# Post-norm recurrent layer and gated feed-forward on eight cores: another order for the tiles of the last quad

## The chip, the cores and the metric

The kernel runs on all 8 cores of one Trainium2 chip, each on its own half sequence, with no exchange between them. The time is that of the slowest core, in device microseconds (us). Engines are named as in the profile: PE is TensorE, DVE is VectorE, ACT is ScalarE, POOL is GpSimd, SP is SyncE.

## The reference

```python
lam = sigmoid(u @ Wl.T + bl);  Bu = u @ Wb.T          # u: (4, 4096, 1024), N = 256
h_t = lam_t * h_{t-1} + Bu_t                            # along the 4096 steps
x = layernorm(u + h @ Wc.T + u * Dp)
gate = x @ wg.T;  up = x @ wu.T                        # hidden size 3072, int weights / 127
y = (silu(gate) * up) @ wd.T
out = layernorm(x + y)
```

## The kernel before

Each core owns 2048 rows of 1024 columns. After the recurrent part the feed-forward part is done in two halves of the rows (m = 0, 1), each over 12 quads of 256 hidden columns, so there are 24 steps n = 0 to 23. Steps up to 21 use a seven-product scheme for 2x2 blocks of matrices; the change is in the last quad's tail, so in n = 22 and n = 23, whose down products are plain (`down_last`).

**One step n on PE** is 14 products s = 0 to 13, gate and up in turn (L476). A product is 8 matmuls into one PSUM bank. Between products PE makes tiles of the down product of earlier steps. A plain tile is 4 matmuls of 128x512 (L392) into one bank; tile i = 2 * tb + dh belongs to block of rows tb (0 to 7) and column half dh.

**The last step (n = 23).** In it PE makes the 16 plain tiles of step 22 ("d0" to "d15", following the tuple DL) and the 16 tiles of step 23 itself, two for each block of rows ("b0" to "b7", in `down_end`). Before the change the order on PE from product 11 on is: product 11, d8 to d11, product 12 (gate), d12 to d15, b0, b1, product 13 (up), b2 to b7. A tile waits until what its bank held has been read, and the first tile of b0 and of b4 wait too for the hidden operands: b0 for h_hi and h_lo of operand 2, b4 for those of operand 5, which come from product 13 by way of an addition (`chain_add`, L979), a multiplication (`mult`, L992), a cast on ACT (`hid_hi`, L694) and a subtraction (`hid_lo`, L1028).

**DVE** adds each d tile to the 128x512 half of its accumulator acc (`add_last`, by `add_to` at L1034) and each b pair, two banks at once, to the whole 128x1024 row block with the row sum (`add_pair`, L1089). **ACT** then squares the block with a sum (`var2`, L782) and takes the root (L786); DVE makes reciprocal and shift (`finish2`, L1098, L1100) and normalises the right half (L1103); ACT normalises the left half (`half2`, L793). SP, and for the very last half ACT's own queue (L805), store the halves.

All engines work through lists written out by hand, in order. ACT's list at the end is var2(0), hid_hi(5), var2(1), half2(0), var2(2), half2(1) and so on to half2(7). DVE's before the change is: ... add_pair(0), add_pair(1), finish2(0), chain_add(5), mult(3), hid_lo(5), add_pair(2), finish2(1), add_pair(3), finish2(2) and so on to finish2(7). Here chain_add(5) is the addition after product 13.

Of the kernel before, what the change touches and what calls it, by code (L numbers as in the profile page):

```python
# [20 lines left out]
NQ = HID // (2 * P)  # L21
# [3 lines left out]
OF = SCALE * SCALE * 2.0 ** 14  # L25

NS = 22
# [16 lines left out]

DF = (0, 0, 0, 0, 1, 1, 2, 1, 2, 2, 2, 1, 2, 2)

DL = (0, 0, 0, 0, 0, 0, 0, 0, 0, 4, 4, 4, 4, 0)

PB = (3, 0, 2, 1, 3, 0, 2, 1)


def made(n):
# [4 lines left out]
def tiles_of(n):  # L57

    if n < NS:
        return 28 * (n // 2 + 1)  # L60
    return 14 * NS + 16 * (n - NS + 1)


def build_nc():
# [102 lines left out]
    with contextlib.ExitStack() as ctx:  # L167
        E = ctx.enter_context
        pp = [E(nc.psum_tensor(f"pp{i}", [P, 1024], F32)) for i in range(4)]
# [75 lines left out]
        def _(e):  # L245
# [149 lines left out]
                        k += 1  # L395
                ins.then_inc(pe_dn, 1)

            def down_end(i0, i1):


                n = 2 * NQ - 1
                v = tiles_of(n - 1)
                for i in range(i0, i1):
                    tb, dh = divmod(i, 2)
                    if tb == 0:
                        e.wait_ge(dve_e, v - 3 + dh)
                    elif tb == 1:
                        if dh == 0:
                            e.wait_ge(act_g, 4 * n + 3)
                        else:  # L410
                            e.wait_ge(dve_m, 4 * n + 3)
                    elif tb == 2:
                        e.wait_ge(dve_e, v - 1 + dh)
                    elif tb == 3:
                        e.wait_ge(dve_c, 6 * n + 5 + dh)
                    else:
                        e.wait_ge(dve_e, v + 2 * (tb - 3))
                    down_last(n, i, 2 * PB[tb] + dh)

            di = 0  # L420
            for n in range(2 * NQ):
                dl = 0
                for s in range(14):
                    k, up = divmod(s, 2)
                    wi, xi = ORDER[k]
                    wt = (wu_o if up else wg_o)[n % 2]

                    if s < 2:
                        e.wait_ge((ld_up if up else ld_g)[n % 2], 16 * (n // 2 + 1))
                    if wi in (4, 5, 2, 6):  # L430
                        e.wait_ge(pool_s, 8 * n + 2 * (4, 5, 2, 6).index(wi) + up + 1)
                    if n == 0 and s == 0:
                        e.wait_ge(act_xh, 16)
                        e.wait_ge(dve_xl, 16)
                    if n == NQ and up == 0:
                        e.wait_ge(ld_x[xi], 32)

                    if k == 0:
                        if n == 0:
                            if up:  # L440
                                e.wait_ge(dve_scan, 15)
                            else:
                                e.wait_ge(act_sig, 15)
                        elif up:
                            e.wait_ge(dve_m, 4 * (n - 1) + 3)
                        else:
                            e.wait_ge(act_g, 4 * (n - 1) + 3)
                    if k == 1:
                        if n:
                            e.wait_ge(dve_c, 6 * (n - 1) + 5 + up)  # L450
                        elif up:
                            e.wait_ge(dve_scan, 16)
                        else:
                            e.wait_ge(act_sig, 16)
                    if k == 2:
                        e.wait_ge(act_s, 6 * n + 1 + up)
                    if k == 3:
                        if n:
                            e.wait_ge(dve_c, 6 * (n - 1) + 1 + up)
                            if n == 1:  # L460

                                e.wait_ge(act_b, 15)
                        else:
                            e.wait_ge(dve_r, 15)
                    if k == 4:
                        e.wait_ge(act_s, 6 * n + 3 + up)
                    if k == 5:
                        e.wait_ge(act_s, 6 * n + 5 + up)
                    if k == 6:
                        e.wait_ge(dve_c, 6 * n + 3 + up)  # L470
                    bk = BANK[k] + up
                    i = 0
                    for dc in range(4):
                        w = slice(wi * 512 + dc * P, wi * 512 + (dc + 1) * P)
                        for lo in (False, True):
                            ins = e.matmul(two(bank(bk)), wt[:, w], xmov(lo, xi, dc),  # L476
                                           start=(i == 0 and k in (0, 1, 3)),
                                           stop=(i == 7 and k in (3, 5, 6)), skip_group_check=True)
                            i += 1
                    ins.then_inc(pe_gu, 1)  # L480
                    if n == 0 and s == 1:
                        tr(2, 2, 2)
                        tr(2, 3, 3)
                    if n == 0 and s in (2, 3, 4, 5):
                        y_block(3, s - 2, 2 + s % 2)
                    if n == 0 and s in (12, 13):
                        tr(3, s - 12, 2 + s % 2)
                    if n == 1 and s in (0, 1):
                        tr(3, s + 2, 2 + s % 2)
                    if n >= 2:  # L490
                        for _ in range((DF if n == 2 else DN[n % 2])[s]):
                            down(di // 28, di % 28)
                            di += 1
                    if n == 2 * NQ - 1:
                        for _ in range(DL[s]):
                            if dl in (2, 3):

                                e.wait_ge(dve_c, 6 * n + dl - 1)
                            else:
                                e.wait_ge(dve_e, di + dl - (1 if dl < 2 else 3))  # L500
                            down_last(n - 1, dl, (6, 7, 4, 5)[dl % 4])
                            dl += 1
                        if s == 12:

                            down_end(0, 4)
            down_end(4, 16)

        @block.scalar
        def _(e):
# [266 lines left out]
                silu(n, 3)  # L776
            def var2(tb):
                i = 2 * (tb % 4) + tb // 4
                e.wait_ge(dve_e, tiles_of(2 * NQ - 2) + 2 * tb + 2)
                if tb:  # L780
                    e.wait_ge(act_v2, tb)
                e.activation(out=junk2, in_=acc[acc_of(1, i)], func=AF.Square,  # L782
                             bias=rsum2[:, tb:tb + 1], scale=-1024.0,
                             accum_out=vsum2[:, tb:tb + 1]).then_inc(act_v2, 1)
                e.wait_ge(act_v2, tb + 1)
                e.activation(out=sd2[:, tb:tb + 1], in_=vsum2[:, tb:tb + 1], func=AF.Sqrt,  # L786
                             bias=eps_sb[:, 0:1], scale=2.0 ** -30).then_inc(act_sd2, 1)
# [16 lines left out]
            a = acc_of(1, 7)  # L804
# [4 lines left out]
        def _(e):  # L809
# [242 lines left out]
            def add_last(n, i, bk):  # L1052
                tb, dh = divmod(i, 2)
                half, b = divmod(tb, 4)
                v = tiles_of(n - 1) + i + 1
                e.wait_ge(pe_dn, v)
                e.wait_ge(dve_e, last[1, half, b, dh])
                add_to(1, half, b, dh, bk)
                last[1, half, b, dh] = v
# [18 lines left out]
                    out=nm2[:, c], in0=mv2.rearrange("p (b v) -> p b v", v=2)[:, c, 0],  # L1078
                    scalar=-1.0, in1=rs2[:, c], op0=OP.mult, op1=OP.mult).then_inc(dve_nm2, 1)

            def add_pair(tb):

                half, b = divmod(tb, 4)
                i = 2 * b + half
                v = tiles_of(2 * NQ - 2) + 2 * tb + 2
                e.wait_ge(pe_dn, v)
                e.wait_ge(dve_e, max(last[1, half, b, 0], last[1, half, b, 1]))
                a = acc[acc_of(1, i)]
                e.scalar_tensor_tensor(out=a, in0=pp[PB[tb]][:, :], scalar=OF, in1=a,  # L1089
                                       op0=OP.mult, op1=OP.add,  # L1090
                                       accum_out=rsum2[:, tb:tb + 1]).then_inc(dve_e, 2)

# [14 lines left out]
            for n in range(2 * NQ):  # L1107
                dl = 0
                for s in range(14):
# [83 lines left out]
                    if n == 2 * NQ - 1:  # L1193
                        for _ in range(DL[s]):
                            add_last(n - 1, dl, (6, 7, 4, 5)[dl % 4])
                            dl += 1
                        if s == 12:
                            add_pair(0)
                            add_pair(1)
                            finish2(0)  # L1200

                    if n == NQ:
                        if s in (8, 10):
# [11 lines left out]
                        norm2(1)  # L1215
            n = 2 * NQ - 1
            mult(n, 3)
            hid_lo(n, 5)
            for tb in range(2, 8):
                add_pair(tb)  # L1220
                finish2(tb - 1)
            finish2(7)

        @block.gpsimd
# [268 lines left out]
```

## Time and profile before

| | |
|---|---|
| median of 3 runs | 1134.76 us (1134.18 to 1166.29) |
| the profiled execution's own time | 1136.11 us |
| its span on the slowest core (core 5) | 1134.6 us |
| spans of the eight cores | 1131.8 to 1134.6 us |
| busy share of the span: PE, DVE, ACT, POOL | 97%, 66%, 36%, 33% |
| chain that ended last: PE, DVE, ACT, issue | 91%, 3%, 2%, 2% |

The span runs from a core's first instruction to its last; the time of an execution has about 1.5 us around it. Busy shares are averages over stages with different limits; the change touches only the last 40 us, so the rows further down are from there.

### The profile page before, as it was taken

To read this page: it belongs to the slowest core of one execution; us is meant where nothing else is said; L and a number is where in the kernel's file an instruction comes from. 1 tells how busy PE (TensorE), PEld (TensorE's weight loads), DVE (VectorE), ACT (ScalarE), POOL (GpSimd) and SP (SyncE) were. 2 spreads that over 40 slices of the span, in tenths; PEclk is the share of its full clock that TensorE was granted. 3 is DMA by queue.
4 is the path that set the end of the run, shared out by engine and by line. 5 is a ranking of instruction groups with operands and counts; after the bars stand their busy time and mean duration, and the time that the engine had idled before them with its cause. 6 is when DMAs were issued, how large, how long until landed. Compare 5 with 4: busy or idle time off the path is not lost.

```text
span 1134.6 us, 17019 instructions; the slowest of 8 cores (1131.8 to 1134.6 us)
## 1 busy us (share of the span) xinstructions
PE 1105.1 (97%) x5150; PEld 504.7 (44%) x5150; DVE 749.4 (66%) x1074; ACT 409.4 (36%) x629; POOL 377.5 (33%) x360
## 2 busy tenths in 40 slices
PE   8999999998899999999999999999999999999994
PEld 3444455544344444444444444444444444444441
DVE  4535578968976566755667568875676666765466
ACT  5422676875322223222232223441323223222116
POOL 0000002335625543345334443355324552353000
PEclk9999999999999999999999999999999999999998
DMA  8933246567272343213331864663331233215004
GB/s 264 314 110 110 84 139 186 128 233 187 73 150 37 48 56 57 31 26 57 56 56 14 214 146 62 156 173 57 57 56 16 42 56 57 39 18 75 1 1 149
DMA packets 36136, 107.53 MB, mean 95 GB/s; under 512 B 3536, under 2 KB 10704, under 8 KB 35920
## 3 DMA queue, kind: packets, MB, share of 16 engines
q0 software_dynamic: 10368, 37.75, 22.7%
q1 hardware_dynamic: 25536, 68.43, 18.9%
q8 instruction: 45, 0.74, 0.3%
q14 instruction: 43, 0.35, 0.1%
q10 hardware_dynamic: 144, 0.26, 0.1%
HBM read 120.06 MB, written 24.12 MB: 127 GB/s over the span
## 4 chain that ended last, share of the span: by engine, by line
PE 91%; DVE 3%; ACT 2%; issue 2%; DMA 1%; SPq 0%; DVEq 0%; ACTq 0%
PE pp L476 48%; PE pp L370 23%; PE pp L251 13%; PE pp L284 4%; PE pp L392 1%; PE pp L320 1%; ACT junk L782 1%; DMA ut<-u_t 1%; PE pp L300 1%; DVE sg L992 1%; DVE h_lo L1028 1%; DVE acc L1034 0%; ACT rowu L552 0%; ACT acc L793 0%; DVE su L979 0%
## 5 line engine op out<-in xcount | busy, mean ns | idle before, releaser
L1034 DVE SCALAR_TENSOR_TENSOR acc<-pp,acc 128x512 f32<-128x512 f32 x324 | 218.9, 686 | 147.2 <-PE pp L370 141.1
L476 PE MATMUL pp<-x_hi,wg_o 128*128 128x512 f16 x672 | 254.7, 379 | 2.6 <-DVE sg L979 1.9
L476 PE MATMUL pp<-x_hi,wu_o 128*128 128x512 f16 x672 | 255.0, 380 | 1.9 <-DVE sg L992 1.0
L476 PE MATMUL pp<-x_lo,wu_o 128*128 128x512 bf16 x672 | 254.9, 379 | 0.0
L476 PE MATMUL pp<-x_lo,wg_o 128*128 128x512 bf16 x672 | 254.7, 379 | 0.0
L370 PE MATMUL pp<-wd_o,h_hi 128*128 128x512 f16 x616 | 233.9, 380 | 4.9 <-DVE acc L1034 4.9
L370 PE MATMUL pp<-wd_o,h_lo 128*128 128x512 f16 x616 | 234.0, 380 | 0.0
L1237 POOL DMA_DIRECT2D wg_o<-wg x24 | 13.9, 580 | 377.0 <-PE pp L476 199.5
L656 ACT COPY sg<-pp 128x512 f32<-128x512 f32 x72 | 42.0, 583 | 219.9 <-PE pp L476 219.9
L1254 POOL TENSOR_TENSOR wg_o<-wg_o 128x512 f16<-128x512 f16 x24 | 28.1, 1169 | 257.4 <-DMA wu_o<-wu 195.8
L476 PEld LDWEIGHTS pp<-x_hi,wg_o 128*128 128x128 f16 x672 | 65.7, 98 | 82.5 <-issue 4.1
L476 PEld LDWEIGHTS pp<-x_hi,wu_o 128*128 128x128 f16 x672 | 65.8, 98 | 81.9 <-issue 3.3
L476 PEld LDWEIGHTS pp<-x_lo,wu_o 128*128 128x128 f16 x672 | 65.8, 98 | 79.2 <-issue 0.6
L476 PEld LDWEIGHTS pp<-x_lo,wg_o 128*128 128x128 f16 x672 | 65.7, 98 | 78.5
L370 PEld LDWEIGHTS pp<-wd_o,h_hi 128*128 128x128 f16 x616 | 60.3, 98 | 81.7 <-issue 10.8
L694 ACT CAST h_hi<-sg 128x512 f16<-128x512 f32 x96 | 59.1, 616 | 93.5 <-DVE sg L992 83.0
L1028 DVE TENSOR_TENSOR h_lo<-sg,h_hi 128x512 bf16<-128x512 f32 x96 | 74.0, 772 | 27.7 <-ACT h_hi L694 27.0
L370 PEld LDWEIGHTS pp<-wd_o,h_lo 128*128 128x128 bf16 x616 | 60.3, 98 | 71.2 <-issue 0.3
L251 PE MATMUL pp<-u_hi,wlb_hi 128*128 128x512 bf16 x224 | 84.9, 379 | 0.0
L251 PE MATMUL pp<-u_lo,wlb_hi 128*128 128x512 bf16 x224 | 84.9, 379 | 0.0
L251 PE MATMUL pp<-u_hi,wlb_lo 128*128 128x512 bf16 x224 | 84.9, 379 | 0.0
L979 DVE TENSOR_TENSOR sg<-sg,pp 128x512 f32<-128x512 f32 x72 | 49.2, 684 | 43.9 <-PE pp L476 22.5
(141 smaller groups left out, 1413.9 us busy)
## 6 DMA issues: line engine op xcount, KB each, us to landing
ut<-u_t SPq DMA_DIRECT2D x28, 512.0 KB, 6.3
wg_o<-wg POOLq DMA_DIRECT2D x24, 512.0 KB, 6.9
wu_o<-wu POOLq DMA_DIRECT2D x24, 512.0 KB, 10.3
wd_o<-wd POOLq DMA_DIRECT2D x24, 512.0 KB, 12.5
acc<-x_s SPq DMA_DIRECT2D x16, 512.0 KB, 6.7
rows<-u_r SPq DMA_DIRECT2D x8, 512.0 KB, 7.5
x_s<-rows SPq DMA_DIRECT2D x8, 512.0 KB, 3.1
out<-acc SPq DMA_DIRECT2D x8, 512.0 KB, 5.6
```

The source lines that it names most:

```text
L251: ins = e.matmul(bank(c), wt[:, w], uu[g % 2][:, u], start=(k == 0), stop=(k == 23))
L284: ins = e.matmul(bank(2 * pair + dh), st[:, s], wt[:, w], start=(k == 0), stop=(k == 5))
L300: ins = e.transpose(pp[pair][:, dl * 512 + b * P:dl * 512 + (b + 1) * P], rows[t][b][:, (d0 + dl) * P:(d0 + dl + 1) * P], id32)
L370: ins = e.matmul(bank(6 + i % 2), ht[n % 3][:, op * 512 + b * P:op * 512 + (b + 1) * P], wd_o[n % 4][:, wb * 512:(wb + 1) * 512], start=(f ...
L476: ins = e.matmul(two(bank(bk)), wt[:, w], xmov(lo, xi, dc), start=(i == 0 and k in (0, 1, 3)), stop=(i == 7 and k in (3, 5, 6)), skip_grou ...
L656: e.copy(out=dst, in_=bank(bk)).then_inc(act_s, 1)
L694: e.copy(out=h_hi[n % 3][:, c], in_=src).then_inc(act_h, 1)
L979: e.tensor_tensor(out=dst, in0=dst, in1=bank((4, 5, 2, 3, 2, 3)[k]), op=OP.add).then_inc(dve_c, 1)
L1028: e.tensor_tensor(out=h_lo[n % 3][:, c], in0=src, in1=h_hi[n % 3][:, c], op=OP.subtract).then_inc(dve_l, 1)
L1034: e.scalar_tensor_tensor(out=a, in0=bank(bk), scalar=OF, in1=a, op0=OP.mult, op1=OP.add).then_inc(dve_e, 1)
L1237: e.dma_start(out=wg_o[n % 2][:, 0:2048], in_=wg_h[q, :, :]).then_inc(ld_g[n % 2], 16)
L1254: e.tensor_tensor(out=blk(w, 4), in0=blk(w, 2), in1=blk(w, 3), op=OP.add).then_inc(pool_s, 1)
```

## The change

On PE, d10 to d15 and the blocks swap places around product 13. The order from product 11 on becomes: product 11, d8, d9, product 12 (gate), b0, b1, product 13 (up), d10, d11, b2, b3, d12 to d15, b4, b5, b6, b7. The same tiles are made, with the same operands; the PSUM bank pairs are given out anew. DVE's list follows: add_pair(0), add_pair(1), chain_add(5), mult(3), adds of d10 and d11, finish2(0), hid_lo(5), add_pair(2), finish2(1), add_pair(3), finish2(2), adds of d12 to d15, add_pair(4), finish2(3) and on as before. ACT's and SP's lists keep their order; only the counts that ACT waits for are renumbered (`tile_at`).

```diff
-DL = (0, 0, 0, 0, 0, 0, 0, 0, 0, 4, 4, 4, 4, 0)
-
-PB = (3, 0, 2, 1, 3, 0, 2, 1)
+DL = (0, 0, 0, 0, 0, 0, 0, 0, 0, 4, 4, 2, 0, 0)
+
+END0 = (("b", 0, 2), ("b", 1, 0))
+END1 = (("d", 10, 3), ("b", 2, 1), ("b", 3, 2), ("d", 12, 0), ("d", 14, 3),
+        ("b", 4, 1), ("b", 5, 2), ("b", 6, 0), ("b", 7, 3))
+
+def tile_at(kind, i):
+    if kind == "d":
+        return i + (1 if i < 10 else 5 if i < 12 else 9)
+    return 2 * i + (12 if i < 2 else 14 if i < 4 else 18)
...
-            def down_end(i0, i1):
+            def down_end(steps):
                 n = 2 * NQ - 1
-                v = tiles_of(n - 1)
-                for i in range(i0, i1):
...
+                v = 14 * NS
+                for kind, i, pair in steps:
+                    for dh in range(2):
+                        if kind == "d":
+                            e.wait_ge(dve_e, v + {10: tile_at("d", 8 + dh), 12: tile_at("b", 1),
+                                                  14: tile_at("d", 10 + dh)}[i])
+                            down_last(n - 1, i + dh, 2 * pair + dh)
+                            continue
+                        if i == 0:
+                            e.wait_ge(dve_e, v + tile_at("d", 6 + dh))
+                        elif i == 1 and dh == 0:
                             e.wait_ge(act_g, 4 * n + 3)
+                        elif i == 1:
+                            e.wait_ge(dve_m, 4 * n + 3)
+                        elif i == 2:
+                            e.wait_ge(dve_c, 6 * n + 5 + dh)
+                        elif i < 6:
+                            e.wait_ge(dve_e, v + tile_at("b", {3: 0, 4: 2, 5: 3}[i]))
                         else:
...
+                            e.wait_ge(dve_e, v + tile_at("d", {6: 12, 7: 14}[i] + dh))
+                        down_last(n, 2 * i + dh, 2 * pair + dh)
...
-                            down_end(0, 4)
-            down_end(4, 16)
+                            down_end(END0)
+            down_end(END1)
...
                         if s == 12:
-                            add_pair(0)
-                            add_pair(1)
-                            finish2(0)
+                            for _, tb, pair in END0:
+                                add_pair(tb, pair)
...
             mult(n, 3)
-            hid_lo(n, 5)
-            for tb in range(2, 8):
-                add_pair(tb)
-                finish2(tb - 1)
+            for kind, i, pair in END1:
+                if kind == "d":
+                    for dh in range(2):
+                        add_last(n - 1, i + dh, 2 * pair + dh)
+                    if i == 10:
+                        finish2(0)
+                        hid_lo(n, 5)
+                else:
+                    add_pair(i, pair)
+                    finish2(i - 1)
             finish2(7)
```

## Rows read from the trace of the kernel before

**Rows 1.** The page, its first part: busy time, share of span, instructions.
```profile
PE 1105.1 (97%) x5150; PEld 504.7 (44%) x5150; DVE 749.4 (66%) x1074; ACT 409.4 (36%) x629; POOL 377.5 (33%) x360
```
**Rows 2.** Spans of the cores and granted TensorE clock, slowest and fastest core.
```profile
core 2: 1131.8 us, clock 0.997
...
core 5: 1134.6 us, clock 0.995
```
**Rows 3.** Chain that ended last, core 5: start us, us, what.
```profile
1111.79 0.70 DVE sg L992
...
1113.15 1.25 ACT junk L782 x2
...
1126.80 1.23 ACT junk L782 x2
```
**Rows 4.** Timeline of ACT: start us, us, instruction, [idle before, releaser].
```profile
1096.08 0.62 ACT L694 CAST h_hi<-sg 128x512 f16<-128x512 f32 x1 [4.87 <-PE pp L392]
...
1107.00 1.15 ACT L782 ACTIVATE junk<-acc,rsum 128x1024 bf16<-128x1024 f32 x1 [5.10 <-DVE acc L1089]
...
1109.62 0.29 ACT L786 ACTIVATE sd<-vsum,eps_sb 128x1 f32<-128x1 f32 x1
1112.63 0.62 ACT L694 CAST h_hi<-sg 128x512 f16<-128x512 f32 x1 [2.72 <-DVE sg L992]
...
1120.13 1.13 ACT L782 ACTIVATE junk<-acc,rsum 128x1024 bf16<-128x1024 f32 x1
...
1128.32 1.53 ACT L793 ACTIVATE acc<-acc,nm,rs 128x512 f32<-128x512 f32 x2
```
**Rows 5.** Timeline of PE: product 11, d8, products 12 and 13, two idle gaps.
```profile
1093.25 0.38 PE L476 MATMUL pp<-x_hi,wu_o 128*128 128x512 f16 x1
...
1094.97 0.38 PE L392 MATMUL pp<-wd_o,h_hi 128*128 128x512 f16 x1
...
1098.43 0.38 PE L476 MATMUL pp<-x_hi,wg_o 128*128 128x512 f16 x1
...
1107.06 0.38 PE L476 MATMUL pp<-x_hi,wu_o 128*128 128x512 f16 x1
...
1111.83 0.38 PE L392 MATMUL pp<-wd_o,h_hi 128*128 128x512 f16 x1 [0.29 <-DVE su L979]
...
1114.25 0.38 PE L392 MATMUL pp<-wd_o,h_hi 128*128 128x512 f16 x1 [1.40 <-DVE h_lo L1028]
```
**Rows 6.** Timeline of DVE over the same stretch.
```profile
1087.01 2.48 DVE L1034 SCALAR_TENSOR_TENSOR acc<-pp,acc 128x512 f32<-128x512 f32 x4
...
1096.18 0.69 DVE L1034 SCALAR_TENSOR_TENSOR acc<-pp,acc 128x512 f32<-128x512 f32 x1 [0.24 <-PE pp L392]
1097.04 0.69 DVE L1034 SCALAR_TENSOR_TENSOR acc<-pp,acc 128x512 f32<-128x512 f32 x1 [0.17 <-PE pp L392]
...
1105.67 1.23 DVE L1089 SCALAR_TENSOR_TENSOR acc<-pp,acc 128x1024 f32<-128x1024 f32 x1 [1.04 <-PE pp L392]
...
1110.01 0.16 DVE L1098 RECIPROCAL rs<-sd 128x1 f32<-128x1 f32 x1 [1.38 <-ACT sd L786]
...
1111.01 0.68 DVE L979 TENSOR_TENSOR su<-su,pp 128x512 f32<-128x512 f32 x1
...
1113.42 0.69 DVE L1028 TENSOR_TENSOR h_lo<-sg,h_hi 128x512 bf16<-128x512 f32 x1 [0.93 <-ACT h_hi L694]
...
1118.59 1.22 DVE L1089 SCALAR_TENSOR_TENSOR acc<-pp,acc 128x1024 f32<-128x1024 f32 x1
...
1120.72 1.22 DVE L1089 SCALAR_TENSOR_TENSOR acc<-pp,acc 128x1024 f32<-128x1024 f32 x1
```
**Rows 7.** Stretches of core 5: busy per engine, then PEclk, DMA share, GB/s.
```profile
1107.00:1115.00 8.00, 6.31 (x30) 2.60 (x28) 4.97 (x9) 4.81 (x9) 0.00 (x0) 1.00 0.00 0
...
1122.00:1130.00 8.00, 0.00 (x0) 0.00 (x0) 5.60 (x16) 7.57 (x14) 0.00 (x0) 0.73 0.62 222
```
**Rows 8.** Timeline of ACT's queue: the last store issued.
```profile
1129.92 0.39 ACTq L805 DMA_DIRECT2D out<-acc  x1
```

More of the change, by code:

```diff
@@ L396, in down_last @@
                 ins.then_inc(pe_dn, 1)
-            def down_end(i0, i1):
+            def down_end(steps):
                 n = 2 * NQ - 1
-                v = tiles_of(n - 1)
-                for i in range(i0, i1):
[L404 to L408, printed above, removed]
-                            e.wait_ge(act_g, 4 * n + 3)
-                        else:
[L411 to L418, printed above, removed]
+                v = 14 * NS
[9 more added lines that the diff above has]
+                        elif i == 1 and dh == 0:
+                            e.wait_ge(act_g, 4 * n + 3)
+                        elif i == 1:
[4 more added lines that the diff above has]
+                            e.wait_ge(dve_e, v + tile_at("b", {3: 0, 4: 2, 5: 3}[i]))
+                        else:
+                            e.wait_ge(dve_e, v + tile_at("d", {6: 12, 7: 14}[i] + dh))
+                        down_last(n, 2 * i + dh, 2 * pair + dh)
             di = 0
@@ L778, in var2 @@
                 i = 2 * (tb % 4) + tb // 4
-                e.wait_ge(dve_e, tiles_of(2 * NQ - 2) + 2 * tb + 2)
+                e.wait_ge(dve_e, 14 * NS + tile_at("b", tb))
                 if tb:
@@ L1054, in add_last @@
                 half, b = divmod(tb, 4)
-                v = tiles_of(n - 1) + i + 1
+                v = 14 * NS + tile_at("d", i)
                 e.wait_ge(pe_dn, v)
@@ L1079, in norm2, with add_pair @@
                     scalar=-1.0, in1=rs2[:, c], op0=OP.mult, op1=OP.mult).then_inc(dve_nm2, 1)
-            def add_pair(tb):
+            def add_pair(tb, pair):
                 half, b = divmod(tb, 4)
                 i = 2 * b + half
-                v = tiles_of(2 * NQ - 2) + 2 * tb + 2
+                v = 14 * NS + tile_at("b", tb)
                 e.wait_ge(pe_dn, v)
@@ L1088, in add_pair @@
                 a = acc[acc_of(1, i)]
-                e.scalar_tensor_tensor(out=a, in0=pp[PB[tb]][:, :], scalar=OF, in1=a,
+                e.scalar_tensor_tensor(out=a, in0=pp[pair][:, :], scalar=OF, in1=a,
                                        op0=OP.mult, op1=OP.add,
```

## The prediction, made before the changed kernel ran

> **What bounds the kernel now.** I read the page first, to see that over the whole span PE is the limit: 97% busy [rows 1]. That average says nothing about the last 40 us, where the change is, so I read next the spans and clocks of the cores. They lie within 2.8 us at an almost full clock [rows 2], and every core works through the same lists, so what core 5 shows holds for all. The chain that ended last shows where PE stops being the limit: until shortly before the first block's add it is PE, then it goes through that add, its square and root, the multiplication after product 13, and from 1113.15 to the end it is ACT, one square after another [rows 3]. The timelines then say why.
>
> *ACT*: block 0's square starts at 1107.00 and its root ends at 1109.91 (a table load lies in between). Then ACT idles 2.72 us until the multiplication has ended, because hid_hi(5) stands ahead of var2(1) in its list. From the square of block 4 (1120.13) to that of block 7 (1126.80) three blocks take 6.67 us, so 2.22 each [rows 3, 4]. This stretch is saturated; the end moves exactly as the square of block 4 moves, if the squares behind it stay 2.22 apart.
>
> *DVE*: it waits 1.38 us for the root of block 0, and only behind finish2(0) comes the addition after product 13, at 1111.01. Product 13 starts at 1107.06 and takes 1.72, so with the lag below it was ready at 1109.12: nearly 2 us lost to the list's order [rows 5, 6]. *PE* idles 0.29 and 1.40 us for the same reason [rows 5]. PE's gaps matter little: b7 would end at 1114.25 + 8 x 0.864 = 1121.2, far before its square at 1126.80.
>
> **The unit costs.** A product is 1094.97 - 1093.25 = 1.72 us. Product 13 starts 8.63 after product 12, with eight tiles between: (8.63 - 1.72) / 8 = 0.864 us for a tile [rows 5]. DVE starts on a PSUM result 0.34 after PE's last issue slot for it: b0 ended at 1107.06 - 1.73 = 1105.33, its add starts at 1105.67 [rows 5, 6]. Four adds of 128x512 in a row take 2.48 with a duration of 0.69 for one, so they start (2.48 - 0.69) / 3 = 0.60, say 0.61, apart [rows 6]. An add_pair with a finish2 behind it takes 2.13 of DVE (1118.59 to 1120.72); finish2 alone 1.00 (1110.01 to 1111.01) [rows 6]. From addition to multiplication is 0.78 [rows 3, 6]. From the start of a block's add to its square is 1107.00 - 1105.67 = 1.33 [rows 4, 6].
>
> **The change part by part.**
>
> *Six tiles leave the stretch ahead of product 13.* It starts 6 x 0.864 = 5.18 us earlier, if nothing stalls ahead of it. One thing may: b0 now comes right behind product 12, and needs h_lo of operand 2. Product 12 starts at 1098.43 - 1.73 = 1096.70 and ends at 1098.42. The cast for h_hi ended at 1096.70 [rows 4]. On DVE only d8 and d9 now stand ahead of h_lo (the second add starts at 1097.04 [rows 6]), so h_lo starts at 1097.65 and ends at 1098.34; PE started 0.14 after the end of such an h_lo (1113.42 + 0.69 to 1114.25) [rows 5, 6], so b0 starts at 1098.48. The stall is 0.06. Its bounds: 0, and 0.86 if DVE is one tile late; I take 0.06. Banks 4 and 5, which b0 takes, were read long before, and so were banks 0 and 1 of b1. b0 and b1 take 3.46, product 13 runs from 1101.94 to 1103.66.
>
> *DVE from product 13 on*, starting each item behind the one before it: the addition at 1103.66 + 0.34 = 1104.00, the multiplication at 1104.78, d10 at 1105.39, d11 at 1106.00 (PE has d11 at 1105.39 + 0.34 = 1105.73), finish2(0) at 1106.61, hid_lo(5) at 1107.61, add_pair(2) at 1108.22, add_pair(3) at 1110.35, the four adds d12 to d15 from 1112.48, add_pair(4) at 1114.92. In the old order finish2(0) stood first and waited for the root; now the root comes well before it: block 0's add starts at 1098.48 + 1.73 + 0.34 = 1100.55, its square at 1101.88, its root ends 2.91 later, at 1104.79 [rows 4]. The 1.38 us wait is gone. ACT's cast for operand 5 starts 0.15 after the multiplication's end (1112.63 against 1111.79 + 0.69), so at 1105.62, and is done by 1106.24, before hid_lo(5) asks; the 0.93 us wait there is gone too [rows 3, 4, 6].
>
> *PE from product 13 on*: d10 and d11 to 1105.39, b2 to 1107.12, b3 to 1108.85, d12 to d15 to 1112.30, b4 to 1114.03, and b7 ends at 1119.2. Every tile is ready 0.34 later, before DVE asks (b4: 1114.37 against 1114.92), so PE is covered by DVE from d10 on, at a cost of nothing. If this cover went, each tile would cost 0.864. The waits for banks look back to adds that DVE has passed: b4 wants the add of b2 (done by 1109.5), d12 that of b1, d14 that of d10.
>
> *What the six moved adds cost.* Nothing is added or removed. Before product 13's addition they ran beside PE; now two stand ahead of add_pair(2), and four, 2.44 us, ahead of add_pair(4), on a DVE that has no idle time. They are on the path. Here ACT will show a gap: the square of block 3 starts at 1110.35 + 1.33 = 1111.68, ACT is free again at 1113.90, and block 4's square starts at 1114.92 + 1.33 = 1116.25. That is 2.35 us idle.
>
> *The sum.* Block 4's square moves from 1120.13 to 1116.25: 3.88 us earlier. Behind it ACT needs 2.22 for a block and DVE 2.13, so ACT keeps its pace and the last square starts at 1122.92. The rest, two halves normalised [rows 4] and the last stores, from issue at 1129.92 to the end at 1134.6, 4.7 us [rows 2, 8], is unchanged: the last four blocks are stored at the same pace. SP's and POOL's queues get no new wait; the stores of blocks 0 to 3 only go out earlier. The span goes from 1134.6 to 1130.7. The profiled execution took 1136.11 in all, so a twin of it would take 1132.2. That execution lies 1.35 above the median of the runs, 1134.76; the predicted median is 1134.76 - 3.88 = 1130.9.
>
> **A rule weighed.** The four adds in a row start 0.61 apart with a duration of 0.69 each, so the next begins before the profiled end of the one before [rows 6]. The Trainium skill ("VectorE: DVE Perf Modes", The DRAIN you can't avoid) says that after each op DVE drains for about its duration less 266 ns before the next starts. Read on top of the duration, that is 0.69 + 0.42 = 1.11 for an add, an estimate from that page; the four would cost 4.4 and the gain would be 1.9. The rows do not show it, and the sum goes by 0.61.
>
> **The rivals.**
>
> *Wider steps on DVE.* Where adds are released one at a time they start 0.86 apart (1096.18, 1097.04 [rows 6]); if the four adds d12 to d15 went so, they would take 3.46 in place of 2.44, and the gain is 2.9: 1131.9. With the one-tile stall of 0.86 ahead of b0 as well, 2.0: 1132.7. Against it: that spacing was PE's, and PE has those four tiles ahead of time. Chance 0.15.
>
> *ACT is the limit throughout.* If DVE did its items faster than in the rows, ACT's block 4 could follow block 3 without the gap, at 1113.90: a gain of 6.2, 1128.5. DVE would have to save 2.35 us in eleven, and the rows have it working at these durations already. Chance 0.03.
>
> *The end does not move.* Something other than the squares sets the end, such as the stores: 222 GB/s over the last blocks, DMA share 0.62 [rows 7]. With 0.38 of the engines' time free they are not the limit, and the gap ahead of block 4 gives them more room. 1134.8. Chance 0.03.
>
> *Slower: PE's clock falls to its lower level.* A matmul is a quarter of a tile, 0.216 us at 2.4 GHz; at 1.2 GHz it would be twice that (an estimate: the pitch scaled by the clock). The 24 matmuls from b0 to product 13 stand on the path; all of them at 1.2 GHz add 5.2 us, 1.3 more than the gain: 1136.1. It turns the sign from 18 such matmuls on (3.88 / 0.216). Against it: the granted clock is 1.00 over 1107 to 1115 in spite of the idle 1.40 us, and falls only in the stretch behind PE's last matmul (0.73) [rows 5, 7]. The new order has fewer gaps there. The Trainium skill ("TensorE: Matmul & The Clock Gate", Part 1) has activity as what releases the full clock, which agrees. Chance 0.02.
>
> **How the numbers follow.** The forecast has the rest, 0.77, with its own range 1130.0 to 1131.9: half a microsecond for the sum and as much for where a median falls (two runs and the profiled one lie 1134.18 to 1136.11). For eight in ten with chip and run I take 1129.0 to 1132.9, which takes in the wider steps. A measurement of this kernel can tell 2%, 22.7 us, from no change; the forecast is 0.34%. No case reaches 2% either way, so within 2% gets 0.98, and 0.01 on each side is left for what I have not seen.
>
> **What would show it.** Right: DVE's addition after product 13 near 1104.0, six adds behind it with finish2(0) not waiting for the root; DVE without idle time from there to add_pair(4); ACT idle about 2.3 us ahead of one square, the fifth; PE's idle of 1.40 gone and its last matmul near 1119. Wrong: a stall over 0.3 ahead of b0; adds of d12 to d15 over 0.7 apart; b4 late on PE, so that add_pair(4) waits for PE; or stores that land later behind the last issue than 4.7 us.

## The result and the profile after

| | before | after |
|---|---|---|
| median | 1134.47 us (10 runs) | 1131.55 us (10 runs) |
| median of the executions that the ratio rests on | 1134.36 us (9) | 1130.71 us (7) |
| ratio, 95% interval | | 0.9969 [0.9958, 0.998] |
| the profiled execution's own time | 1136.11 us | 1130.63 us |
| its span, slowest core | 1134.6 us (core 5) | 1129.1 us (core 4) |
| tail, mean of eight cores | 34.68 us | 30.79 us |

The ratio is 3.5 us of 1134.5 (2.3 to 4.8 by the interval). Executions in which the cores of a die had a lower granted clock are in the medians but not in the ratio, and as cores 0 to 3 had such a clock (about 0.945) in all executions of e1 to e4 below, these four are read by the tails and rows of cores 4 to 7 alone.

*Tail* is the measure for the rest of this document: from the start of the multiplication that reads product 11 (the last L992 before, L1006 after, that writes `sg` from `pp`; the "anchor") to the issue of the last store. All kernels here do the same work up to the end of product 11, 0.27 ahead of the anchor. The tail varies by 0.02 us over the eight cores before and after, and by at most 0.05 over the cores read in the other runs, while a core's anchor varies by 2 us and more within one execution (1093.1 to 1095.2 before), and the time from the last issue to the end by about 0.9 (3.76 to 4.68). So it tells a few tenths apart where the time of a run can't. "+x" below is x us behind the anchor.

The page of the changed kernel, busy times, then its chain that ended last from product 13 on (start us, us, what):

```profile
PE 1104.0 (98%) x5150; PEld 504.7 (45%) x5150; DVE 751.8 (67%) x1074; ACT 409.8 (36%) x629; POOL 373.3 (33%) x360
```
```profile
1101.19 1.73 PE pp L490 x8
1102.92 3.47 PE pp L402 x16
...
1106.68 0.53 DVE h_lo L1042
...
1107.29 1.23 DVE acc L1103 x2
...
1112.16 1.19 DVE acc L1048 x2
...
1113.95 1.23 DVE acc L1103 x2
...
1115.32 1.25 ACT junk L796 x2
```

Before, this chain went from the multiplication straight to ACT's squares [rows 3]. Now it runs on DVE (with PE making tiles beside it) until add_pair(4) at 1113.95, and only from the fifth square on along ACT. The timeline of DVE over the same stretch, core 4 (the anchor is at 1094.35), has no idle time between the addition after product 13 and add_pair(4):

```profile
1094.35 0.69 DVE L1006 SCALAR_TENSOR_TENSOR sg<-pp,sg 128x512 f32<-128x512 f32 x1 [0.78 <-PE pp L490]
...
1103.10 0.69 DVE L993 TENSOR_TENSOR su<-su,pp 128x512 f32<-128x512 f32 x1 [0.49 <-PE pp L490]
1103.89 0.69 DVE L1006 SCALAR_TENSOR_TENSOR sg<-su,sg 128x512 f32<-128x512 f32 x1
1104.50 1.28 DVE L1048 SCALAR_TENSOR_TENSOR acc<-pp,acc 128x512 f32<-128x512 f32 x2
1105.70 0.15 DVE L1112 RECIPROCAL rs<-sd 128x1 f32<-128x1 f32 x1
...
1111.56 2.48 DVE L1048 SCALAR_TENSOR_TENSOR acc<-pp,acc 128x512 f32<-128x512 f32 x4
1113.95 1.21 DVE L1103 SCALAR_TENSOR_TENSOR acc<-pp,acc 128x1024 f32<-128x1024 f32 x1
```

The reciprocal for block 0, which had waited 1.38 us for the root [rows 6], finds it ready. ACT, which had been saturated from its second square on [rows 4], now has gaps; these are its third, fourth, fifth and last square:

```profile
1108.66 1.15 ACT L796 ACTIVATE junk<-acc,rsum 128x1024 bf16<-128x1024 f32 x1 [0.80 <-DVE acc L1103]
...
1110.90 1.13 ACT L796 ACTIVATE junk<-acc,rsum 128x1024 bf16<-128x1024 f32 x1
...
1115.32 1.15 ACT L796 ACTIVATE junk<-acc,rsum 128x1024 bf16<-128x1024 f32 x1 [2.10 <-DVE acc L1103]
...
1122.01 1.13 ACT L796 ACTIVATE junk<-acc,rsum 128x1024 bf16<-128x1024 f32 x1
```

### The profile page after: what moved, and what is told of

It reads as the page before. It is cut to its first block, busy times and chain, and to the rows that moved or that the text cites. A ratio compares the mean times of both kernels' runs of the same rounds, so it can differ in the third digit from the quotient of the medians.

```text
span 1129.1 us, 17019 instructions; the slowest of 8 cores (1126.8 to 1129.1 us)
## 1 busy us (share of the span) xinstructions
PE 1104.0 (98%) x5150; PEld 504.7 (45%) x5150; DVE 751.8 (67%) x1074; ACT 409.8 (36%) x629; POOL 373.3 (33%) x360
## 4 chain that ended last, share of the span: by engine, by line
PE 93%; DVE 3%; ACT 2%; issue 2%; DVEq 0%; POOL 0%; ACTq 0%; POOLq 0%
PE pp L490 49%; PE pp L380 23%; PE pp L261 13%; PE pp L294 4%; PE pp L330 2%; PE pp L402 1%; PE pp L310 1%; DVE h_lo L1042 1%; PE pp L317 1%; DVE acc L1048 0%; DVE sg L1006 0%; ACT junk L796 0%; ACT rowu L566 0%; DVE acc L1103 0%; ACT acc L807 0%
## 5 line engine op out<-in xcount | busy, mean ns | idle before, releaser
L1042 DVE TENSOR_TENSOR h_lo<-sg,h_hi 128x512 bf16<-128x512 f32 x96 | 76.9, 802 | 26.6 <-ACT h_hi L708 26.0
```

Source lines behind the costliest of these rows:

```text
L1042: e.tensor_tensor(out=h_lo[n % 3][:, c], in0=src, in1=h_hi[n % 3][:, c], op=OP.subtract).then_inc(dve_l, 1)
```

## The experiments

### e1: DVE's list alone

The kernel before, with finish2(0) moved behind product 13's multiplication.

```diff
                             add_pair(0)
                             add_pair(1)
-                            finish2(0)
...
             mult(n, 3)
+            finish2(0)
             hid_lo(n, 5)
```

> The kernel before with one edit in DVE's list: finish2(0) goes behind the addition and multiplication after product 13. PE's order stays as before. The tail is measured from the multiplication that reads product 11 to the issue of the last store: 34.68 us before, 30.79 after, within 0.02 on every core. My theory: the list's order alone held up product 13's addition from 13.88 to 15.77 behind that multiplication, so this edit alone brings 1.89 and the tail is 32.8; the other 2.0 of the 3.89 comes from PE's new order. Rival A, PE's order is all of it and the list only follows: 34.7. Rival B, the list is all of it: near 30.8.

Measured: tail 32.84 (mean of cores 4 to 7), against 34.68 and 30.79. DVE on core 4, whose anchor is at 1093.17:

```profile
1107.05 0.69 DVE L979 TENSOR_TENSOR su<-su,pp 128x512 f32<-128x512 f32 x1 [0.49 <-PE pp L476]
...
1108.45 0.16 DVE L1098 RECIPROCAL rs<-sd 128x1 f32<-128x1 f32 x1
```

The addition comes at +13.88, as soon as product 13 is there, and both rivals fall. Of the 3.89 us the list's order gives 1.84 without one tile moved on PE; the other 2.05 need the tiles moved.

### e2: finish2(0) back in front

The changed kernel, with finish2(0) where it was before.

```diff
                             for _, tb, pair in END0:
                                 add_pair(tb, pair)
+                            finish2(0)
...
                     if i == 10:
-                        finish2(0)
                         hid_lo(n, 5)
```

> The changed kernel with finish2(0) put back ahead of product 13's addition on DVE, PE's order as changed. My theory: DVE then waits for the root of block 0 and runs finish2(0) first; the addition starts 1.87 later than in the changed kernel, and 1.0 of it comes back because finish2(0) is gone from its later place, so the tail is 30.79 + 0.87 = 31.7. Rival, the list's order doesn't matter once PE's tiles are moved: 30.8. Rival, nothing comes back: 32.7.

Measured: 31.68. The same wait as before comes back, in core 4's DVE timeline:

```profile
1102.64 0.16 DVE L1112 RECIPROCAL rs<-sd 128x1 f32<-128x1 f32 x1 [1.38 <-ACT sd L800]
...
1103.64 0.68 DVE L993 TENSOR_TENSOR su<-su,pp 128x512 f32<-128x512 f32 x1
```

So this one item's place is worth 1.84 with the old order of tiles and 0.89 with the new; counted the other way, the tiles alone bring 3.00 (34.68 - 31.68) and the list the last 0.89. How the gain is shared out depends on which of the two comes first. With the old order ACT's cast, and with it all squares, hung on product 13's multiplication, and the whole delay went through. With the new one DVE is the limit: its addition starts at +10.63 (the anchor is at 1093.01) in place of +8.75, so it loses 1.88 there, and it gets 1.0 back further on, where finish2(0) would have stood.

### e3: the adds of d14 and d15 further on

The changed kernel, with another END1; the counts in `tile_at` and the waits for banks are made to match.

```diff
-END1 = (("d", 10, 3), ("b", 2, 1), ("b", 3, 2), ("d", 12, 0), ("d", 14, 3),
-        ("b", 4, 1), ("b", 5, 2), ("b", 6, 0), ("b", 7, 3))
+END1 = (("d", 10, 3), ("b", 2, 1), ("b", 3, 2), ("d", 12, 0), ("b", 4, 3),
+        ("b", 5, 1), ("d", 14, 2), ("b", 6, 0), ("b", 7, 3))
```

> The changed kernel with d14 and d15 moved from ahead of b4 to ahead of b6, on PE and DVE alike (bank pairs given anew). My theory: DVE's whole list from product 13 on is the limit up to the last block, so two adds (1.22 us) taken from ahead of block 4 come back ahead of block 6. The fifth square starts 1.22 earlier, ACT's idle time ahead of it falls from 2.10 to about 0.9, a new gap of about 1 appears ahead of the square of block 6, and the tail gains only what DVE had in hand at the last block, 0.1 to 0.4: 30.4 to 30.7. Rival, ACT's gap ahead of block 4 is what the adds cost and ACT is the limit behind it: the whole 1.22 is kept, 29.6.

Measured: 30.62. ACT's squares of blocks 4 and 6, core 4, anchor at 1093.35:

```profile
1113.13 1.15 ACT L802 ACTIVATE junk<-acc,rsum 128x1024 bf16<-128x1024 f32 x1 [0.91 <-DVE acc L1109]
...
1118.60 1.15 ACT L802 ACTIVATE junk<-acc,rsum 128x1024 bf16<-128x1024 f32 x1 [0.91 <-DVE acc L1109]
```

The gap of 2.10 splits in two of 0.91, and only 0.17 of the 1.2 us is kept. What the moved adds cost is not their place ahead of block 4: DVE has this work to do before the last block wherever it stands (add_pair(7) starts at +26.01 here and at +26.00 in the changed kernel). ACT's 2.10 us gap in the changed kernel is not 2.10 us to be had by reordering.

### e4: POOL normalises four right halves

The changed kernel with NPOOL = 4, in `finish2` and at the end of POOL's list; SP waits for `pool_o` for these halves.

```diff
+                if tb < NPOOL:
+                    return
                 e.wait_ge(dve_nm2, 4 + 2 * tb + 2)
                 e.tensor_scalar(out=a, in0=a, scalar1=rs2[:, c], scalar2=nm2[:, c],
...
+            for tb in range(NPOOL):
...
+                e.wait_ge(dve_nm2, 4 + 2 * tb + 2)
+                e.tensor_scalar(out=a, in0=a, scalar1=rs2[:, c], scalar2=nm2[:, c],
+                                op0=OP.mult, op1=OP.add).then_inc(pool_o, 1)
```

> The changed kernel with the normalising of the right halves of blocks 0 to 3 given to POOL, which is idle there. My theory, DVE's list is the limit up to add_pair(4): three of these (blocks 0 to 2) stand ahead of add_pair(4) and take 0.46 each of DVE, so the fifth square starts 1.38 earlier and the tail is 29.4. Rival A, the limit is elsewhere (PE, or ACT's own order): 30.8. Rival B, POOL's passes over SBUF slow DVE's instructions beside them: DVE's own durations rise above 0.69 and 1.22, and the tail is 30 or more.

Measured: 30.31 on cores 4 to 7, a gain of 0.48 where 1.38 was expected. DVE, core 4:

```profile
1108.94 0.16 DVE L1113 RECIPROCAL rs<-sd 128x1 f32<-128x1 f32 x1 [0.29 <-ACT sd L801]
...
1109.38 2.48 DVE L1049 SCALAR_TENSOR_TENSOR acc<-pp,acc 128x512 f32<-128x512 f32 x4
1112.55 1.22 DVE L1104 SCALAR_TENSOR_TENSOR acc<-pp,acc 128x1024 f32<-128x1024 f32 x1 [0.69 <-PE pp L403]
```

The expectation missed because it forgot PE, and rival A is right in part. DVE gives up 0.69 us to a wait for b4 and 0.29 to one for a root; the prediction itself had b4 ready only 0.55 ahead of add_pair(4) (1114.37 against 1114.92), and here that margin is used up. It also had the size of a half a little low: from add_pair(2) to add_pair(3) DVE takes 1.58 in place of 2.13, so a half is worth 0.55 and not 0.46. Three of them free 1.65, of which the two waits take 1.17 counted from start to start. Rival B falls: the durations beside POOL's passes are unchanged (2.48 and 1.22).

### e5 and e6: four tiles, or none, between products 11 and 12

The changed kernel with other lists, first those of e5, then those of e6; bank pairs and waits are made to match.

```diff
-DL = (0, 0, 0, 0, 0, 0, 0, 0, 0, 4, 4, 2, 0, 0)
+DL = (0, 0, 0, 0, 0, 0, 0, 0, 0, 4, 4, 4, 0, 0)
+END1 = (('b', 2, 1), ('b', 3, 2), ('d', 12, 0), ('d', 14, 3), ('b', 4, 1), ('b', 5, 2), ('b', 6, 0), ('b', 7, 3))
...
-DL = (0, 0, 0, 0, 0, 0, 0, 0, 0, 4, 4, 2, 0, 0)
+DL = (0, 0, 0, 0, 0, 0, 0, 0, 0, 4, 4, 0, 0, 0)
+END1 = (('d', 8, 3), ('b', 2, 1), ('b', 3, 2), ('d', 10, 0), ('d', 12, 3), ('d', 14, 1), ('b', 4, 2), ('b', 5, 0), ('b', 6, 3), ('b', 7, 1))
```

> The changed kernel with d10 and d11 made ahead of product 12 again (four tiles there in place of two), all else as in the changed kernel. My theory: product 13 comes two tiles (1.73 us) later, but two adds (1.22) no longer stand behind it on DVE; the tail is 30.79 + 1.73 - 1.22 = 31.3, and h_lo for b0 has time in hand. Rival, only PE's distance to product 13 counts: 32.5. Rival, only DVE's adds behind product 13 count: 29.6.

Measured: 31.45, 0.15 more than expected. The addition after product 13 came at +10.47, as worked out. About half of the rest is a wait that I had left out, at block 2's reciprocal on core 4:

```profile
1109.68 1.22 DVE L1118 SCALAR_TENSOR_TENSOR acc<-pp,acc 128x1024 f32<-128x1024 f32 x1
...
1110.91 0.17 DVE L1127 RECIPROCAL rs<-sd 128x1 f32<-128x1 f32 x1
```

It starts 1.23 behind add_pair(3), where the changed kernel takes 1.14. That block's square had to wait until ACT was through with block 1's root and block 0's left half. The other part is that moving the two adds away freed 1.16 between the addition and hid_lo(5), not 1.22.

> The changed kernel with d8 and d9 too moved behind product 13, so that b0 follows products 11 and 12 with no tile between them. My theory: b0 has to wait for h_lo of operand 2, 1.00 us, which takes more than half of the 1.73 that product 13 gains; product 13's addition starts 0.76 earlier than in the changed kernel, at 7.99 behind the anchor, and two more adds cost 1.22, so the tail is 31.25. Rival, h_lo doesn't hold b0: addition at 7.0 and tail 30.3.

Measured: 31.26. PE, core 4, anchor at 1093.77: the last matmul of product 12, then the first of b0.

```profile
1095.01 0.38 PE L505 MATMUL pp<-x_lo,wg_o 128*128 128x512 bf16 x1
1096.23 0.38 PE L421 MATMUL pp<-wd_o,h_hi 128*128 128x512 f16 x1 [0.85 <-DVE h_lo L1057]
```

The second starts 1.22 behind the first, so PE stands still for 1.00 (1.22 less a pitch of 0.22), and the addition comes at +7.98. Two tiles between products 11 and 12 are thus just what hides h_lo: with none, b0 waits 1.00 us for it. Both neighbours are slower, by 0.66 and 0.47 us.

### e7: e3's order with POOL's halves, and the changed kernel beside it

e3's diff and e4's together, with NPOOL = 6.

> Order of e3 (d14 and d15 ahead of b6) together with POOL normalising the right halves of blocks 0 to 5. In e4 DVE then waited 0.69 us for PE to make b4; here b4 comes two tiles earlier on PE. My theory: the fifth square starts near 18.8 behind the anchor, DVE, ACT and PE are all close to their limits in the last blocks, the last square starts at 25.7 (b7 ends on PE at 24.0, + 0.34 + 1.33) and the tail is 28.8 to 29.0: 1.9 less than the changed kernel, 5.8 less than before, a ratio to before of 0.995. Rival, the list of DVE stays the limit because POOL's passes slow it: 30 or more.

Measured: tail 29.31 on all eight cores; median 1129.47 us (5 runs) against 1134.39 for the kernel before (10 runs), ratio 0.9956 [0.9942, 0.997]. It is 1.48 us better in the tail than the changed kernel and 5.37 better than the kernel before. The expectation was 0.3 to 0.5 too low. DVE, core 4, anchor at 1092.77, blocks 5, 6 and 7, then ACT's last two squares:

```profile
1112.23 1.23 DVE L1110 SCALAR_TENSOR_TENSOR acc<-pp,acc 128x1024 f32<-128x1024 f32 x1 [0.51 <-PE pp L403]
...
1115.33 1.23 DVE L1110 SCALAR_TENSOR_TENSOR acc<-pp,acc 128x1024 f32<-128x1024 f32 x1 [0.23 <-PE pp L403]
...
1117.06 1.23 DVE L1110 SCALAR_TENSOR_TENSOR acc<-pp,acc 128x1024 f32<-128x1024 f32 x1 [0.15 <-PE pp L403]
```
```profile
1116.72 1.15 ACT L803 ACTIVATE junk<-acc,rsum 128x1024 bf16<-128x1024 f32 x1 [0.62 <-DVE acc L1110]
...
1118.95 1.13 ACT L803 ACTIVATE junk<-acc,rsum 128x1024 bf16<-128x1024 f32 x1
```

I had taken the last square from the end of b7 on PE. But the square of block 6 is already tied to PE (b6 ends there at +22.23, + 0.34 + 1.33 = +23.9), and ACT needs 2.22 more to the last: +26.1, measured +26.18. From here PE is the limit again, up to the last block but one. One thing stays open: add_pair(5) starts about 0.34 later than PE's end of b5 (+18.78) and the usual 0.34 give, on all eight cores. POOL's pass on block 3 starts just when DVE could have begun:

```profile
1111.90 0.77 POOL L1350 TENSOR_SCALAR acc<-acc,rs,nm 128x512 f32<-128x512 f32 x1 [2.26 <-DVE nm L1121]
```

Whether the two belong together no run shows. It does not move the end, as ACT was busy until then and add_pair(6) waits for PE in any case. Nor does e7 say how much of its gain the order brings and how much the two further halves: both were changed at once.

> The changed kernel once more, beside the others on one chip: tail 30.79, ratio to before 0.9966 (3.89 us of 1134.5). Rival, that the stores or the stretches ahead of the tail differ from chip to chip by more than the tail gains: a ratio outside 0.995 to 0.998.

Measured: tail 30.79, median 1130.69 us (6 runs) against 1134.39, ratio 0.9968 [0.9956, 0.9981]. The effect is the same as in the first comparison.

## Why the prediction was right, point by point

- **The sum.** Forecast 3.88 us for the span's tail, measured 3.89. Part of that agreement is luck: add_pair(4) came 0.08 earlier than put, but its square started 1.37 behind it and not 1.33. The forecast median, 1130.9, was 0.6 under the median of all runs (1131.55) and 0.2 over that of the seven in the ratio (1130.71) and of the later six (1130.69). Here too two errors of opposite sign meet: the sum started from 1134.76, 0.4 above the 1134.36 of the nine runs before, and between these medians the time fell by 3.65, not 3.88. e1 and e2 show the two mechanisms that it named: the list's order brings 1.84 with the tiles unmoved and 0.89 with them moved, the tiles bring the rest.
- **Six tiles ahead of product 13.** Its addition was put at 1104.00 on the clock of the profile before, which is +8.76; it came at +8.75. The stall ahead of b0 was put at 0.06; on core 4 the first matmul of b0 starts 0.26 behind the last of product 12 in place of 0.22, so 0.04. e6 shows that the cover, d8 and d9, is real and barely enough.
- **DVE without a pause.** Confirmed by the timeline. add_pair(4) was put at +19.68 and came at +19.60, since four adds in a row start 0.60 apart, not 0.61, and a few others like it.
- **The fourth square was missed.** I put it at 1111.68, +16.44, by DVE; it came at +16.55, because ACT was still busy with block 2's root and block 1's left half. It cost nothing, as ACT waits behind it anyway; the gap ahead of the fifth square was put at 2.35 and is 2.10 in the profile, or 2.20 counted as the prediction did, from 2.22 behind the fourth square. The same neglect, asking of each block only when DVE delivers and not when ACT is free or PE ready, is behind the misses of the expectations of e4 (0.9) and e7 (0.3 to 0.5) and behind about half of e5's 0.15.
- **ACT's pace behind the fifth square.** Forecast 2.22 a block and a last square at +27.68; measured +27.66.
- **PE covered by DVE.** Right, but thinner than "at a cost of nothing" sounds. b4 was 0.55 us ahead by the prediction's own numbers and 0.49 by the trace: b5's first matmul, which ends b4, starts at 1113.12, so b4 was ready for DVE at 1113.46, and add_pair(4) started at 1113.95. For d11 the prediction had only 0.27 in hand (1105.73 against 1106.00). e4 used up the margin at b4.

```profile
1113.12 0.38 PE L402 MATMUL pp<-wd_o,h_hi 128*128 128x512 f16 x1
```

- **The profiled execution.** A twin of it was to take 1132.2; the one profiled took 1130.63. The tail is not the reason. The slowest core reached the anchor 0.89 earlier (1094.35 against 1095.24), and its last store was issued 4.0 instead of 4.7 us before the end. The prediction took the 4.7 as fixed; it varies from core to core by 0.9 with no change in the kernel.
- **The rivals.** Wider steps on DVE: the row of four adds, 2.48 for four, refutes them. By it the drain that the Trainium skill has behind each DVE op ("VectorE: DVE Perf Modes", The DRAIN you can't avoid) does not come on top of the profile's duration here; read so, the gain would have been 1.9 by the four adds alone, and less still with d10 and d11, which the prediction left out of this rival. ACT as the limit throughout: refuted by the 2.10 gap, and e3 shows one case where another order of the same work only moves it. An end that does not move, and a clock at its lower level: the tail moved on every core, and the granted clock is 1.00 over PE's last stretches, from before b0 to past b7. Columns as in [rows 7]:

```profile
1095.00:1103.00 8.00, 8.00 (x39) 3.51 (x38) 5.18 (x9) 3.20 (x5) 0.00 (x0) 1.00 0.00 0
1103.00:1111.00 8.00, 8.00 (x39) 3.64 (x38) 7.25 (x17) 5.88 (x12) 0.00 (x0) 1.00 0.18 69
1111.00:1119.00 8.00, 7.46 (x35) 3.19 (x33) 7.48 (x16) 5.62 (x11) 0.00 (x0) 1.00 0.41 152
```

## What to carry to other kernels

At the end of a kernel, where the engine that was the limit runs dry, walk the lists of all engines item by item and take for each start the latest of three times: its engine free, its operand ready, its buffer read. An item in a hand-written list that waits for a long chain on another engine (here 1.38 us for a root) should stand behind what is ready, above all behind what other engines wait for. A gap on the engine that ends last is not time to be had by reordering if the engine that feeds it has no pause; there less work on the feeding engine has to come first, as e3 (0.17) and e4 (0.48) show, and each such step uses up the margin of the next one.

## What the runs showed of the hardware that I had not expected

POOL's normalising of a 128x512 half takes 0.77 us (1.14 or 1.15 for the first, which alone runs beside h_lo, a DVE instruction with both inputs in SBUF; whether that is the reason no run shows), and DVE's instructions beside it keep their durations: 1.22 to 1.23 for an add_pair, 0.69 for h_lo, 2.48 for four adds. I had expected some loss from both engines working in SBUF. The one late start, add_pair(5) in e7, stays open. One row of POOL in e7, core 4:

```profile
1106.90 0.77 POOL L1350 TENSOR_SCALAR acc<-acc,rs,nm 128x512 f32<-128x512 f32 x1 [1.01 <-DVE nm L1121]
```

And the tail of the changed kernel is 30.79 in both profiled executions, with no core more than 0.02 us from it, although the same cores reach the anchor up to 3 us apart (1091.15 to 1094.41 in the second).
